# Rope tables made on chip, two pre-norms folded into weights and evacuations, masks first in the maxima, score steps interleaved, and a new order

**Trace summary.** The page is one execution under the profiler, slowest core; times in us unless marked ns, Lnnn a source line. Parts: engine busy times, 40 slices in busy tenths (PEclk is TensorE's granted clock), DMA queues, the critical chain, the costliest instruction groups (busy, mean ns, idle before and its releaser), DMA issues.

```text
span 115.0 us, 3194 instructions; the slowest of 8 cores (113.8 to 115.0 us)
## 1 busy us (share of the span) xinstructions
PE 103.2 (90%) x1206; PEld 81.0 (70%) x1206; DVE 81.7 (71%) x276; ACT 68.4 (59%) x175; POOL 40.3 (35%) x81
## 2 busy tenths in 40 slices
PE   6956899996889599888989999999999999999991
PEld 4733487874657465557766768767888889999991
DVE  0167998768859889797589979955441348979871
ACT  4011889787269744949772567966899652255120
POOL 7726004434213051485532133570455333112100
PEclk9999999999999999999999999999999999999999
DMA  3989950000000000000000000000000000000101
GB/s 46 209 241 311 303 214 6 3 0 9 0 0 0 6 0 1 0 4 1 7 0 6 1 1 3 6 0 1 7 0 6 0 0 6 0 0 0 49 2 46
DMA packets 2078, 4.30 MB, mean 37 GB/s; under 512 B 208, under 2 KB 1296, under 8 KB 1936
## 3 DMA queue, kind: packets, MB, share of 16 engines
q1 hardware_dynamic: 1920, 3.84, 11.8%
q10 hardware_dynamic: 144, 0.26, 1.2%
HBM read 3.81 MB, written 0.26 MB: 35 GB/s over the span
## 4 chain that ended last, share of the span: by engine, by line
PE 65%; DVE 19%; ACT 5%; DMA 4%; issue 2%; POOL 1%; DVEq 0%
PE bank L586 15%; PE bank L529 8%; PE bank L399 8%; PE bank L550 7%; PE bank L593 6%; PE bank L502 6%; PE bank L406 4%; DMA x_in<-x_dram 4%; DVE mneg L914 4%; PE bank L462 3%; PE bank L444 2%; PE bank L624 2%; PE bank L507 2%; PE bank L510 2%; ACT p L717 2%
## 5 line engine op out<-in xcount | busy, mean ns | idle before, releaser
L914 DVE TENSOR_REDUCE mneg<-bank 128x1 f32<-128x512 f32 (+3 forms) x48 | 25.6, 594 | 5.0 <-PE bank L507 4.4
L717 ACT ACTIVATE p<-bank 128x512 f32<-128x512 f32 (+1 forms) x48 | 21.6, 532 | 5.2 <-PE bank L529 4.9
L1061 POOL TENSOR_SCALAR_AFFINE_SELECT p<-p 128x256 f32<-128x256 f32 x32 | 12.6, 408 | 24.4 <-ACT p L717 23.6
L743 ACT ACTIVATE p<-bank 128x256 f32<-128x256 f32 (+2 forms) x21 | 8.8, 433 | 10.7 <-PE bank L586 10.3
L624 PE MATMUL bank<-zeros 128*128 128x256 bf16 x80 | 12.3, 310 | 1.1 <-DVE zeros L1032 1.1
L529 PE MATMUL bank<-q_s,k_s 32*128 32x128 f32 x160 | 11.4, 282 | 0.9 <-DVE mneg L914 0.7
L529 PEld LDWEIGHTS bank<-q_s,k_s 32*128 32x128 f32 x160 | 9.3, 185 | 3.9 <-issue 3.5
L624 PEld LDWEIGHTS bank<-zeros 128*128 128x128 bf16 x80 | 8.6, 112 | 3.5 <-DVE zeros L1032 1.1
L550 PE MATMUL bank<-p,v2x 128*32 128x128 f32 x320 | 10.4, 275 | 0.0
L586 PE MATMUL bank<-p,sb_experts 128*128 128x128 f32 (+1 forms) x60 | 10.2, 312 | 0.0
L586 PE MATMUL bank<-xfT,sb_experts 128*128 128x128 f32 (+1 forms) x54 | 9.6, 316 | 0.0
(11 more groups left out here) (142 smaller groups left out, 193.0 us busy)
## 6 DMA issues: line engine op xcount, KB each, us to landing
sb_experts<-experts_dram SPq DMA_DIRECT2D x1, 1600.0 KB, 14.1
sb_rope<-rope_dram SPq DMA_DIRECT2D x2, 512.0 KB, 8.8
sb_third<-third_dram SPq DMA_DIRECT2D x1, 322.0 KB, 9.9
sb_second<-second_dram SPq DMA_DIRECT2D x1, 258.5 KB, 8.2
sb_first<-first_dram ACTq DMA_DIRECT2D x1, 256.0 KB, 4.2
x_in<-x_dram SPq DMA_DIRECT2D x2, 128.0 KB, 4.4
q_s<-mT SPq DMA_DIRECT2D x8, 4.0 KB
out_dram<-x_in SPq DMA_DIRECT2D x1, 128.0 KB, 3.2
```

Of the source, the lines that this page charges most:

```text
L717: A_(p2[t, x, kp][:, j].rearrange("p a k n -> p (a k n)"), src[:, 0:256 * len(keys(t, kp))], ACT.Exp, scale=float(D) ** -0.5).then_inc(S[" ...
L743: A_(hidden[c][dst][:, 0:blocks, :].rearrange("p m n -> p (m n)"), src[:, 0:128 * len(chunk(c)) * blocks], func, **affine)\
L914: V.tensor_reduce(out, scores, AX.X, ALU.max, negate=True).then_inc(S["max_read"], 1)
L1061: Q.affine_select(out=diag, in_=diag, compare_op=ALU.is_ge, fill=0.0, base=0, pattern=[[0, 2], [1, 128]], channel_multiplier=-1).then_inc( ...
```

**Old kernel.**

| | before |
|---|---|
| time, median of 3 runs | 117.37 us (117.19 to 117.98) |
| span of the profiled execution, slowest core | 115.0 us |
| the profiled execution's cores | 113.8 to 115.0 us |
| PE busy | 103.2 us (90%) |
| DVE busy | 81.7 us (71%) |
| ACT busy | 68.4 us (59%) |
| POOL busy | 40.3 us (35%) |
| mean granted TensorE clock of the cores | 0.996 to 1.000 |
| share of PE in the chain that ended last | 65%, DVE 19%, ACT 5%, DMA 4% |

**Reference program.**

```python
x = x + retention(_layernorm(x))      # Wq, Wk, Wv, rope, decay mask, group norm, Wo
x = x + block(_layernorm(x))
...
# retention: 16 heads of 8, T = 512, C = 128
q, k, v = (proj(Wq), proj(Wk), proj(Wv))
q, k = _apply_rope(q, cos, sin), _apply_rope(k, cos, sin)
qk = jnp.einsum('bhtd,bhsd->bhts', q, k) * (1.0 / np.sqrt(DH)) * decay[None]
out = groupnorm_per_head(jnp.einsum('bhts,bhsd->bhtd', qk, v)) * gn_weight + gn_bias
return jnp.einsum('btc,oc->bto', out, Wo)
...
# block: softmax attention, then four experts, the best two of four by the gate
h = _rms(x, n1_w)
q, k, v = _rms(heads(wq), qn_w), _rms(heads(wk), kn_w), heads(wv)
attn = softmax(where(causal, q @ k.T * HD ** -0.5, -inf))
x = x + zero_first_32_columns((attn @ v) @ wo.T)
xf = _rms(x, n2_w)
wts = top2_renormalised(softmax(xf @ gate_w.T))
return x + zero_first_32_columns(sum(wts[:, e] * expert_e(xf) for e in range(4)))
```

**Modification.**

- The rope tables (512 KB in two loads) are no longer loaded. A load of 96 columns brings the decays and the plain cosines and sines, and steps TB multiply them, two tiles on VectorE and two on GpSimd. The identity, the triangle and the mask of minus 1e30 are made on GpSimd instead of loaded. x lies in DRAM as it will lie in SBUF.
- The first norm: x itself is transposed. The mean is taken out by a matmul of the weights with a centring matrix (W1), and the reciprocal root is multiplied in where the projections are read (RP, V1). The clears of v1x and v2x move from GpSimd to VectorE.
- The second norm: a matmul adds the transposed x to the transposed output of Wo in PSUM (WT), with the mean taken out in the weights (W2). Steps HN and H are gone; the scale comes in at HV, HR, RM and the values' copy.
- In MX the mask's matmul comes ahead of the scores. Score steps that stand joined by "+" in the table have their matmuls interleaved over four quadrants. The EX steps have a semaphore of their own.
- The router takes fewer VectorE steps. The table is new; only one WM step is left, the first.

The diff, cut:

```diff
 LOADS = {
-    "first": (("id", C), ("qkv1", 3 * C)),
-    "rope0": (("cos0", PT * 2 * C), ("sin0", PT * 2 * C)),
-    "second": (("state", C), ("g128", 1), ("tri", C), ("centre", C), ("gn", 2), ("o1", C), ("n12", 2)),
-    "rope1": (("cos1", PT * 2 * C), ("sin1", PT * 2 * C)),
-    "third": (("qkv2", 3 * C), ("qk", 2 * D), ("neg", C), ("o2", CM), ("gate", E), ("before", E * E)),
+    "first": (("qkv1", 3 * C),),
+    "turns": (("decay", 2 * H), ("cos", NT * D), ("sin", NT * D)),
+    "second": (("state", C), ("g128", 1), ("centre", C), ("gn", 2), ("o1", C), ("n12", 2)),
+    "third": (("qkv2", 3 * C), ("qk", 2 * D), ("o2", CM), ("gate", E), ("ties", E * E)),
...
-WM 32, CL 1, LN 0, XT 0, Q1 0, LN 1, Q1 1, XT 1, Q1 2, RP 0, RP 1, Q1 3, CL 0, HI 1 0 0
...
-GN 0, N1 1, GV 1, SC 3 0, GR 1, GN 1, V1 3, SC 3 1, ON 0, RO 2, ON 1, WO1 0, WO1 1, RO 3
-WM 4, X1 0, X1 1, N1 2, HN 0, HN 1, H 0, GV 2, H 1, GR 2, Q2 0, GN 2, HV 0, Q2 1
-WM 5, HR 0, WQ 0, ON 2, HV 1, WQ 1, HR 1, RM 0, RM 1, HI 2 1 0, HI 2 0 0, HI 2 1 1, HI 2 0 1, LO 2 0 0
-WM 10, LO 2 1 0, LO 2 0 1, WO1 2, S2 0 0, S2 1 0, LO 2 1 1, X1 2, S2 0 1, Z 0, S2 1 1, MX 0 1 0, MX 0 1 1, HN 2
...
-RM 2, SH 0 0, EX 0 1 0 1, MX 1 0 1, WM 12, HI 2 0 2, MT 1 1, HI 2 1 2, Z 1, LO 2 0 2, LO 2 1 2, MX 1 0 0, EX 0 0 0 0, SH 1 1
-EX 1 0 0 1, WM 8, MX 3 1 0, MT 3 0, PV 1 0 0, MX 3 1 1, S2 0 2, SH 3 0, EX 3 0 1 0, PV 1 1 0, N2 0, OT 1, MT 3 1, N2 1
...
+WM 32 0, W1, XT 0, LN 0, TB 0, TB 2, XT 1, TB 1, LN 1, Q1 0, Q1 1, W2, Q1 2, CM, Q1 3, TB 3, RP 0, RP 1, HI 1 0 0, HI 1 1 0
+V1 0, LO 1 0 0, HI 1 0 1, LO 1 1 0, HI 1 1 1, S1 0 0, RP 2, S1 1 0, LO 1 1 1, V1 1, V1 2, LO 1 0 1, QT 0, RP 3, SC 0 0 + SC 0 1
+ST 0, ST 1, ST 2, HI 1 0 2, LO 1 0 2, S1 0 1, S1 1 1, HI 1 1 2, V1 3, LO 1 1 2, QT 1, RO 0, SC 1 0 + SC 1 1, S1 0 2, N1 0, GV 0
+S1 1 2, GR 0, GN 0, S1 1 3, S1 0 3, RO 1, SC 2 0, ON 0, SC 2 1 + SC 3 0, WT 0, QT 2, WO1 0, X1 0, N1 1, SC 3 1, Q2 0, WQ 0, GV 1
+GR 1, HV 0, HR 0, GN 1, RO 2, Z 0, RO 3, RM 0, ON 1, WO1 1, X1 1, HI 2 1 0, HI 2 0 0, LO 2 0 0, WT 1, N1 2, GV 2, Q2 1, GR 2
...
+MX 1 0 0 + EX 0 1 0 1, S2 1 2, S2 0 3, MX 1 1 0, MT 1 0, MX 3 0 1, S2 0 2, MT 1 1, SH 1 1, MX 3 0 0, EX 1 1 0 1, MX 3 1 1
+SH 1 0, EX 1 0 0 0 + EX 1 0 0 1, MT 3 0, SH 3 0, EX 1 1 0 0, MX 3 1 0, PV 1 0 0, MX 2 0 1, EX 3 0 1 0, PV 1 1 0, OT 1, MT 3 1
+SH 3 1, EX 3 0 0 0, MX 2 0 0 + EX 3 0 0 1, PV 0 0 0, PV 0 1 0, OT 0, EX 3 1 0 0, N2 1, N2 0, MT 2 0, SH 2 0, EX 3 0 1 1
...
-        return [("MX", t, x, 2 * p + j, a) for j in range(2) for a in range(2 if t >= PT else 1)]
+        return [("MX", t, x, 2 * p + j, a) for a in range(2 if t >= PT else 1) for j in range(2)]
...
-        "cos0": cosd[0], "cos1": cosd[1], "sin0": sind[0], "sin1": sind[1],
+        "decay": np.concatenate([dq, dk], 1).astype(f), "cos": by_token(cos), "sin": by_token(sin),
         "state": (same * g128[:, None]).astype(f),
         "g128": g128[:, None].astype(f),
         "centre": (np.eye(C) - same / D).astype(f),
-        "tri": (r[:, None] <= r[None, :]).astype(f),
-        "neg": np.where(r[None, :] > r[:, None], NEG, 0.0).astype(f),
-        "id": np.eye(128, dtype=f),
-        "before": np.tile((np.arange(E)[None, :] < np.arange(E)[:, None]).astype(f).reshape(1, E * E), (128, 1)),
+        "ties": np.tile(np.where(np.arange(E)[None, :] < np.arange(E)[:, None], -TINY, 0.0).astype(f).reshape(1, E * E), (128, 1)),
...
+            def centred(k, source, done):
+
+                def run():
+                    pe.wait_ge(done, 1)
+                    once(loaded[source], 16)
+                    product((f"W{k}",), [mean[:, k - 1, :]], w[f"qkv{k}"], 3 * C)
+                return run
+
             def xt(h):
-                pe.wait_ge(S["xn_ready"], NTH["LN", h])
-                once(loaded["first"], 16)
-                transposed(("XT", h), [nat[:, t, :] for t in chunk(h, LEAD)])
+                once(ident_made, 1)
+                pe.wait_ge(x_loaded[h], 16)
+                transposed(("XT", h), [x_in[:, t, :] for t in chunk(h, LEAD)])
 
             def q1(t):
-                pe.wait_ge(S["xnT_ready"], NTH["XT", index(LEAD, t)])
-                product(("Q1", t), [cT[:, tile(t)]], w["qkv1"], 3 * C)
+                once(w1_ready, 1)
+                pe.wait_ge(S["xT_ready"], NTH["XT", index(LEAD, t)])
+                product(("Q1", t), [xT[:, tile(t)]], w["qkv1"], 3 * C)
...
-            def ht(h):
-                pe.wait_ge(S["h_ready"], NTH["HN", h])
-                transposed(("H", h), [nat[:, t, :] for t in chunk(h, MID)])
+            def wt(h):
+
+                dst, = fill(("WT", h))
+                n = 128 * MID[h][1]
+                P.matmul(dst[:, 0:n], ident[:], xT[:, columns(MID, h)], start=True, stop=False, skip_group_check=True)
+                pe.wait_ge(S["onT_ready"], NTH["ON", h])
+                P.matmul(dst[:, 0:n], w["o1"], cT[:, columns(MID, h)], start=False, stop=True, skip_group_check=True).then_inc(filled, 1)
 
             def q2(t):
-                pe.wait_ge(S["hT_ready"], NTH["H", index(MID, t)])
-                once(loaded["third"], 16)
-                product(("Q2", t), [cT[:, tile(t)]], w["qkv2"], 3 * C)
+                once(w2_ready, 1)
+                pe.wait_ge(S["hT_ready"], NTH["WT", index(MID, t)])
+                product(("Q2", t), [xT[:, tile(t)]], w["qkv2"], 3 * C)
...
+            def maxima_begin(t, x, pair):
+
+                until("copied2", [NTH["S2", 1, k] for k in range(t + 1)] + [NTH["S2", 0, t]])
+                once(masks_made, 1)
+                n, units = 128 * (t + 1), [u for u in units_of(("MX", t, x, pair))]
+                dst = fill(*units)
+                for d in dst:
+                    if t >= PT:
+                        P.matmul(d[:, n - 128:n], idb[:], negb[:], start=True, stop=False, skip_group_check=True)
+                    else:
+                        out = d[:, 0:2 * n].rearrange("p (a n) -> p a n", a=2)[:, :, n - 128:n]
+                        P.matmul(out, idb[:], negb[:].unsqueeze(1).broadcast_to([128, 2, 128]), start=True, stop=False, skip_group_check=True)
+                return dst
+
+            def maxima_round(dst, a, t, x, pair):
+
+                n = 128 * (t + 1)
+                for j in range(2):
+                    rows = slice(SW * (2 * pair + j), SW * (2 * pair + j) + SW)
+                    out = dst[2 * a + j][:, 0:n] if t >= PT else dst[j][:, n * a:n * a + n]
+                    last = P.matmul(out, qks[0][rows, 2 * x + a, tile(t)], qks[1][rows, 2 * x + a, 0:n],
+                                    start=False, stop=True, skip_group_check=True)
+                    if t >= PT or a == 1:
+                        last.then_inc(filled, 1)
...
+            def scores_both(first, second):
+
+                dst, also = scores_begin(*first), scores_begin(*second)
+                n, m = 2 * len(keys(first[0], first[2])), 2 * len(keys(second[0], second[2]))
+                for r in range(m):
+                    if r < n:
+                        scores_round(dst, r, *first)
+                    scores_round(also, r, *second)
+
+            def maxima_and_scores(first, second):
+
+                dst, also = maxima_begin(*first), scores_begin(*second)
+                m = len(keys(second[0], second[2]))
                 for a in range(2):
-                    for i, k in enumerate(ks):
-                        at = 128 * (len(ks) * a + i)
-                        for b, j in enumerate(js):
-                            rows = slice(SW * j, SW * j + SW)
-                            last = P.matmul(dst[b][:, at:at + 128], qks[1][rows, 2 * x + a, tile(k)], qks[0][rows, 2 * x + a, tile(t)],
-                                            start=True, stop=True, skip_group_check=True)
-                            if a == 1 and k == ks[-1]:
-                                last.then_inc(filled, 1)
+                    maxima_round(dst, a, *first)
+                    for r in range(m * a, m * a + m):
+                        scores_round(also, r, *second)
...
-                A_(values(v1x, t, SHIFT), src[:, 2 * C:3 * C].rearrange("p (h d) -> p h d", d=D), ACT.Copy).then_inc(S["v1_ready"], 1)
+                A_(values(v1x, t, SHIFT), src[:, 2 * C:3 * C].rearrange("p (h d) -> p h d", d=D), ACT.Copy, scale=lead_y[:, t:t + 1])\
+                    .then_inc(S["v1_ready"], 1)
+
+            def weights(k, dst, done):
+
+                def run():
+                    A_(dst, source((f"W{k}",))[:, 0:3 * C], ACT.Copy).then_inc(done, 1)
+                return run
...
+            def heads_root(h):
+
+                act.wait_ge(S["h_scale"], NTH["X1", index(MID, chunk(h, SECOND)[-1])])
+                act.wait_ge(S["heads_sum"], h + 1)
+                at = part(SECOND, h)
+                for t in chunk(h, SECOND):
+                    last = A_(heads_l[:, t, :], heads_s[:, t, :], ACT.Ln, scale=h_s[:, t:t + 1], bias=eps[:, 1:2])
+                last.then_inc(S["heads_log"], 1)
+                act.wait_ge(S["heads_log"], h + 1)
```

(153 more changed lines are left out.)

249 lines of the change are left out of this document (111 added, 138 removed), and 2 rows, old and new, of the table READ.

**Predicted.** The prediction took PE as the bound, busy 103.2 of 115.0 us with 65% of the chain of waits. Its terms, 1.2 + 1.7 + 1.5 + 1.0 - 0.5 + 1.0 = 5.9 us off 117.37 us, gave 111.5 us, range 108.5 to 115.5 us.

**After the run.** The edit cost 3.5% of the run time.

| | before | after |
|---|---|---|
| time, median of 6 runs | 117.44 us (117.09 to 117.98) | 122.23 us (121.21 to 123.64) |
| span of the profiled execution, slowest core | 115.0 us | 119.6 us |
| spans of its cores | 113.8 to 115.0 us | 116.4 to 119.6 us |
| mean granted TensorE clock | 0.996 to 1.000 | 0.895 to 0.941 |

The change made the kernel slower: ratio 1.0346, 95% interval 1.0288 to 1.0405. (The ratio leaves disturbed executions out and rests on two of the changed kernel's six, 121.21 and 121.74 us; the medians of the table hold all six.)

A forecast was written before the change was run, and what follows sets the result against it.

The forecast's parts named there:

- The matmuls on zeros: Throughout PE's work: 48 of 80 matmuls on zeros go, 5 to 6 us of PE, of which 1.5 us counted as saved.
- a falling clock as the way to the other side: Around 25 to 40 us PE idles more without zeros, clock falls to a half: about 121 us; slower by over 1%, chance 0.09.
- Front: Before the rope of tile 0: x transposed as it lands, no normed x on DVE, rope about 1.2 us earlier.
- Middle: From first product with Wo to second projections: one accumulated product and a copy replace 3.9 us of steps; 1.7 us counted saved.
- Interleaved scores: Score matmuls: with four quadrants for two, about half of the 160 might go a quarter faster, saving 1 us.
- Folding's cost: Folding the weights and adding x in PSUM: costs PE about 1.5 us, of which 0.5 us counts against the gain.
- the new order: Order of steps in the whole kernel: fewer gaps, valued at 1 us saved.

**Why the prediction was wrong.**

**The main cause of the outcome.** The kernel became slower because the change took 48 matmuls on zeros out of TensorE's waits, and the granted clock then fell to half in stretches between 15 and 72 us. Taken out of the kernel before, alone, they made it 130.18 us in place of 117.25 us (ratio 1.106). Put back into the changed kernel, 48 at other places, they made it 118.05 us in place of 122.23 us; with 30 more where the clock still fell it took 116.97 us, with the clock at 0.995 to 1.000.

The Trainium skill, "TensorE: Matmul & The Clock Gate", section "What's actually happening", says that "the default state is throttled, and activity releases the throttle." The traces agree in part: in the changed kernel the clock of the slowest core fell to 0.50 in a stretch with 3.82 us of matmuls in 5, and was back at 1.00 at 71 us, after a stretch with 5.00 of 5 us. But the stretch from 50 to 55 us had 5.00 of 5 us too, and the clock stayed at 0.50 behind it.

**The matmuls on zeros, counted as 1.5 us saved.** This is the step that failed. The prediction priced the 48 as PE time at 0.11 to 0.14 us each, of which 1.5 us would be won, and its sum left the clock at full speed without them. Taken out alone they lost 12.9 us (12.4 us by the ratio). What they cost was small besides, where it can be read: in the kernel before, 19 of them stood between the last product of the retention and the first transposes of the second layer, 8.78 us apart with them and without; in the changed kernel, 20 of them put off the first scores of the softmax by 0.08 us. The prediction did name a falling clock as the way to the other side, at about 121 us, and gave it 0.09. Its time was close (122.2 us), its chance far too small, and the rest of its account was off: it expected the idling at 25 to 40 us and some ten microseconds of PE work at half clock, and on the slowest core the clock was low for 24 us, from 47 to 71 us.

**Front, 1.2 us counted for an earlier rope.** From the start of the first moments to the first rope operation the kernel before took 5.06 us (5.38 to 10.44) and the changed one 4.12 us (5.69 to 9.81), so that part was about right. But the clears that moved to DVE now stand ahead of the moments, which start at 5.70 us in place of 4.55 us (medians of the eight cores). The first rope operation starts at 9.51 us in place of 9.72 us: 0.2 us are left of the 1.2. Then a rope operation with the scale folded in is longer: two of them take 0.61 us, against 0.47 us.

**Middle, 1.7 us counted for the shorter second norm.** Right in kind. At full clock (78 matmuls on zeros added), by the medians of the eight cores, the first transposes of the second layer came 4.6 us earlier (33.56 in place of 38.17 us), the first maxima 3.3 us (36.82 in place of 40.07 us) and the first scores of the softmax only 1.1 us (44.94 in place of 46.05 us). On the slowest cores, between the first maxima and the first scores the kernel before kept PE busy for all of 5.97 us; the changed one, with no zeros put back, had 7.15 us of PE work there and 0.88 us of waiting in 8.03 us, with DVE busy for 7.12 us. So part of the gain went into work that the new order puts ahead of the scores, and part into TensorE waiting for DVE. On this core the clock fell in the next such wait, of 1.08 us, at 47 us.

**Interleaved scores, 1.0 us counted for four quadrants in place of two.** Wrong in what it would bring. The softmax scores kept PE busy for 11.44 us before, for 12.03 us in the new order at full clock (78 matmuls on zeros added) without the interleaving, and for 11.55 us with it. So the interleaving won back 0.5 us of PE that the new order had lost, and none of it reached the time: 116.97 us with it and 117.00 us without. The Trainium skill, "TensorE: Matmul & The Clock Gate", section "The mechanism" of the part on packing small matmuls, says that matmuls in different row groups overlap. The traces agree: sixteen scores in one pair of quadrants took 1.11 us, sixteen in four quadrants 0.67 us. But two steps in different pairs overlap without being interleaved, in 0.69 us, and the old order had such neighbours too (0.80 us at 54.23 us). The prediction took two steps in one pair of quadrants, 1.03 us for sixteen, as the rule, and expected half of all scores to go a quarter faster.

**Masks first.** The matmuls of the maxima took 9.09 us of PE before and 9.13 us after, at full clock. No effect of it is seen there; it was not tested by itself.

**Folding's cost, 0.5 us counted, and the new order, 1.0 us.** The changed kernel with 78 matmuls on zeros has its clock full, as the kernel before with 48 behind the first 32. On their slowest cores, with one matmul on zeros at 0.105 us, PE's busy time without these went from 103.2 - 48 x 0.105 = 98.2 us to 107.7 - 78 x 0.105 = 99.5 us (an estimate). So the folded weights and the residual in PSUM added up to 1.3 us of PE work, near the 1.5 us of the prediction; how much of it counts in the time is not shown. PE's idle time went from 115.0 - 103.2 = 11.8 us to 115.2 - 107.7 = 7.5 us. That is not 4.3 us won, since the 30 further matmuls on zeros also fill waits.

How fast the changed kernel would be at full clock with no more matmuls on zeros than before can't be run. The further 30 cost at most 2.4 us: sixteen of them put off PE's work by 0.94 us, and the other fourteen cost at most their full price, 0.105 us each. So the changed kernel would take 114.6 us or more (an estimate), and front, middle, interleaving, folding and order together are worth between 0.3 and 2.7 us, where the prediction summed them to 4.4 us. These terms were too high in sum even with the clock set aside.

**What to carry to other kernels.**

A matmul that computes nothing may be what holds the clock: before the change that drops such work is judged, take it out alone, and look at the row of the granted clock on every core. It costs little where TensorE would wait anyway (20 of them 0.08 us), and its full price, 0.102 us each, once the waits are filled. A new order places TensorE's waits elsewhere, so such matmuls have to be placed anew: 48 in the new order left the mean clock at 0.951 to 0.985 over ten executions, 78 at 0.995 to 1.000. On eight cores the time is that of the core where the clock falls worst, so the median core understates the loss.

**What the runs showed of the hardware that was not expected.**

- The busy share of PE in a stretch didn't tell whether the clock would hold. In the kernel before it stood at 1.00 with PE busy for 3.59 of 5 us from 35 to 40 us:

```profile
35.00:40.00 5.00, 3.59 (x30) 2.90 (x29) 4.52 (x20) 3.98 (x14) 0.92 (x2) 1.00 0.00 0
```

  In the changed kernel with 48 matmuls on zeros put back it fell behind two stretches with 4.53 and 4.50 of 5 us. What else the two differ in, such as the kind of matmul, was not tested.
- The clock fell without a long wait. On the slowest core of the changed kernel the longest wait of PE between 40 us and the fall was the last, of 1.08 us.
- The same program on eight cores of one chip saw the clock fall at different places: at 15 us on some cores and not on others, and for 24 us on end on one against short pieces on another. The six executions spread over 2.4 us, while with 78 matmuls on zeros ten spread over 0.09 us.
- The 78 matmuls on zeros are no warrant: without the interleaving, one execution of eleven took 130.64 us, with a mean clock of 0.827 on two cores.
- The cores start their work apart: x landed so that the first moments began between 4.19 and 5.38 us on the eight cores of the kernel before, and the spans (113.8 to 115.0 us) follow this.
- The first 32 matmuls on zeros took 5.76 us in the kernel before, 0.18 us each, against 0.105 us later, though the row of the granted clock reads 1.00 there as well.
- Sixteen score matmuls on 32 rows took 1.11 us in one pair of quadrants, 0.69 us as two steps in two pairs one after the other, and 0.67 us interleaved over the four.
